# Feed-forward's middle norm moved to ScalarE with residual copies by tile; last stage's shifts and last two norms reordered

### Which function is being tuned?

```python
x = L0_attn_hidden_states                                   # (4, 256, 512) float32
x = _layernorm(x + _L0_attn_ref(x, Wq, Wkv, Wo))            # 32 heads of 16, one shared key/value head, ALiBi
x = _layernorm(x + _L0_ffn_ref(x, ln_w, gate_w, up_w, down_w))
x = _layernorm(x + _L1_attn_ref(x, weight_qkv, weight_proj))  # attention over the axis of 4, 8 kv heads x 4
x = _layernorm(x + _L1_ffn_ref(x, w_latent, dec_w, dec_b, bias))
...
def _L0_ffn_ref(x, ln_w, gate_w, up_w, down_w):
    nx = x * rsqrt(mean(square(x)) + 1e-5) * ln_w
    g, u = nx @ gate_w.T, nx @ up_w.T                       # 1792 wide
    return (silu(g) * u) @ down_w.T
...
def _L1_ffn_ref(x, w_latent, dec_w, dec_b, bias):
    w = ...                                                 # (512, 512), decoded from the latents
    return x @ w.T + bias
...
def _layernorm(x, eps=1e-05):
    return (x - mean(x)) / sqrt(var(x) + eps)               # over the 512 features
```

### What does the change do?

Between the halves of the feed-forward the moments of all four tiles come first on VectorE, then the two shifts; the norm itself is done by ScalarE, ahead of the first chunk's tanh, and VectorE copies each tile's residual as soon as that tile's bank has been read. In the last stage `shifts(0)` and `shifts(2)` move ahead of the moments behind them, and ScalarE takes tile 4's high part ahead of the norm of tiles 6 and 7. At the very end the moments of tile 6's result are taken before tile 7's result is added, and the last tile is normalised by VectorE instead of ScalarE.

```diff
@@ -932,10 +932,11 @@
         CHUNKS = 2 * NI
 
         n2, gu2 = sh.n2, sh.gu2
+        last_sb = sem("last_sb")
         fd2 = [[units(ot2[1], 1, 1), units(ot2[1], 2, 1)], [ws2[0][:], ws2[1][:]]]
         th, gated, h = (units(o, i, 1) for i in range(3))
         h2 = [[units(ot2[0], 0, 1), units(ot2[0], 1, 1)], [units(ot2[0], 2, 1), units(ot2[1], 0, 1)]]
-        tmp, pair_tmp = tiles_norm_temps(nc, ctx, "f_rms", T), tiles_norm_temps(nc, ctx, "f_ln", 2)
+        tmp = tiles_norm_temps(nc, ctx, "f_rms", T)
         s_tmp = tiles_norm_temps(nc, ctx, "s_ln", 2)
         ps_g, ps_u, ps_r = sh.ps_g, sh.ps_u, banks[:, 4:8, :]
 
@@ -948,6 +949,7 @@
         d_hi, d_lo = f_sem("d_hi"), f_sem("d_lo")
         tanh_sb, h_sb, h_hi, h_lo, r_ps = (f_sem(n) for n in ("tanh_sb", "h_sb", "h_hi", "h_lo", "r_ps"))
         w_ps, w_sb = f_sem("w_ps"), f_sem("w_sb")
+        fshift_sb = f_sem("shift_sb")
         block = ctx.enter_context(nc.Block())
 
         def tile(half, s):
@@ -1052,7 +1054,10 @@
             sp.wait_ge(ws_lo, G1)
             sp.dma_start(bias_row, bias.partition_broadcast(P)).then_inc(b_in, 16)
             for j in range(LT):
-                sp.wait_ge(out_sb, j + 1)
+                if j < LT - 1:
+                    sp.wait_ge(out_sb, j + 1)
+                else:
+                    sp.wait_ge(last_sb, 1)
                 sp.dma_start(out_view[:, j % S, j // S, :], y[j]).then_inc(y_out, 16)
             sp.wait_ge(y_out, 16 * LT)
 
@@ -1072,7 +1077,9 @@
                 nc.gpsimd.tensor_tensor(sh.xr[:, t, :], f_tile(1, t), tmp["rstd"][:, t:t + 1].broadcast_to([P, D]),
                                         ALU.mult).then_inc(xr_sb, 1)
             for i in range(T // 2):
-                f_power(i + 2, pair_tmp["ve"], pair_tmp["rstd"], 2)
+                pool.wait_ge(f_var, i + 2)
+                nc.gpsimd.tensor_tensor(jrstd[:, 2 * i:2 * i + 2], jve[:, 2 * i:2 * i + 2], sh.mhalf[:].broadcast_to([P, 2]),
+                                        ALU.pow).then_inc(f_rstd, 1)
 
             def difference(half, s):
                 nc.gpsimd.tensor_tensor(diff[half][:, s - 1, :], tile(half, s), tile(half, 0), ALU.subtract).then_inc(pdiff_sb, 1)
@@ -1179,6 +1186,10 @@
                 if half == 1:
                     n_high(half)
                     gate_up_high(first + 1, 1, pairs)
+                    for t in range(T):
+                        act.wait_ge(fshift_sb, t // 2 + 1)
+                        nc.scalar.activation(f_tile(0, t), ps_r[:, t, :], ACT.Identity, bias=jshift[:, t:t + 1],
+                                             scale=jrstd[:, t:t + 1]).then_inc(first_sb, 1)
                 chunk(first, 0, pairs)
                 gate_up_high(first + 2, 0, pairs + 1)
                 chunk(first + 1, 1, pairs)
@@ -1341,12 +1352,14 @@
                 lt_high(j)
             for j in range(S, LT):
                 normalised(j, l_tiles[j], norm_sb)
-            for j in range(S, LT):
+                if j == S + 1:
+                    lt_high(S)
+            for j in range(S + 1, LT):
                 lt_high(j)
                 if j % 2 == 1:
                     for k in (j - 5, j - 4):
                         normalised(LT + k, y[k], out_sb)
-            for k in range(S, LT):
+            for k in range(S, LT - 1):
                 normalised(LT + k, y[k], out_sb)
 
         @block.vector
@@ -1365,17 +1378,22 @@
                                                    in1=n2[0][:, kc, :].bitcast(F32), op0=ALU.mult,
                                                    op1=ALU.subtract).then_inc(nt_lo, 1)
 
-            def residual(half):
-                for t in range(T):
-                    last = nc.vector.tensor_copy(ps_r[:, t, :], f_tile(half, t))
-                last.then_inc(r_start, 1)
-
-            def norm(half):
-                for i in range(T // 2):
-                    pair = range(2 * i, 2 * i + 2)
-                    dve.wait_ge(r_ps, T * NI * (half + 1) - T + pair.stop)
-                    layer_norm_tiles(nc, own, lambda: dve.wait_ge(f_rstd, 2 * half + i + 2), pair_tmp,
-                                     [ps_r[:, t, :] for t in pair], [f_tile(half, t) for t in pair], f_var, first_sb)
+            def first_moments(i):
+                pair = range(2 * i, 2 * i + 2)
+                dve.wait_ge(r_ps, T * NI - T + pair.stop)
+                for t in pair:
+                    own.step(nc.vector.bn_stats(jstats[:, t, :], ps_r[:, t, :]))
+                own.settle()
+                for t in pair:
+                    own.step(nc.vector.bn_aggr(jmv[:, t, :], jstats[:, t, :]))
+                own.settle()
+                nc.vector.tensor_scalar_add(jve[:, 2 * i:2 * i + 2], jmv[:, 2 * i:2 * i + 2, 1], LN_EPS).then_inc(f_var, 1)
+
+            def first_shifts(i):
+                pair = slice(2 * i, 2 * i + 2)
+                dve.wait_ge(f_rstd, i + 2)
+                nc.vector.scalar_tensor_tensor(out=jshift[:, pair], in0=jmv[:, pair, 0], scalar=-1.0, in1=jrstd[:, pair],
+                                               op0=ALU.mult, op1=ALU.mult).then_inc(fshift_sb, 1)
 
             def chunk(n, e):
 
@@ -1410,7 +1428,9 @@
             last_sequence()
             chunk(0, 0)
             dve.wait_ge(r_open, 1)
-            residual(0)
+            for t in range(T):
+                last = nc.vector.tensor_copy(ps_r[:, t, :], f_tile(0, t))
+            last.then_inc(r_start, 1)
             gate_up_low(2, 0)
             chunk(1, 1)
             last_norm()
@@ -1425,9 +1445,14 @@
             chunk(NI - 1, 1)
             n_low(1)
             gate_up_low(NI + 1, 1)
-            norm(0)
-            dve.wait_ge(first_sb, T)
-            residual(1)
+            first_moments(0)
+            first_moments(1)
+            first_shifts(0)
+            first_shifts(1)
+            for t in range(T):
+                dve.wait_ge(first_sb, t + 1)
+                last = nc.vector.tensor_copy(ps_r[:, t, :], f_tile(1, t))
+            last.then_inc(r_start, 1)
             chunk(NI, 0)
             with dve.Fori(0, NI // 2 - 1) as it:
                 own.enter(it, 2)
@@ -1609,9 +1634,10 @@
             for i in range(2):
                 for s in (2 * i, 2 * i + 1):
                     add_first(0, s)
+                if i == 1:
+                    shifts(0)
                 dve.wait_ge(sum_sb, 2 * i + 2)
                 variances(i, l_tiles[2 * i:2 * i + 2])
-            shifts(0)
             shifts(1)
             for s in range(S):
                 add_first(1, s)
@@ -1624,8 +1650,8 @@
             dve.wait_ge(y_sb, R * STEPS)
             variances(2, l_tiles[4:6])
             lt_low(3)
+            shifts(2)
             variances(3, l_tiles[6:8])
-            shifts(2)
             shifts(3)
             results(0)
             lt_low(4)
@@ -1637,8 +1663,18 @@
             shifts(5)
             results(2)
             shifts(6)
-            results(3)
+            for j in (LT - 2, LT - 1):
+                result(j)
+                dve.wait_ge(res_sb, j + 1)
+                own.step(nc.vector.bn_stats(stats[:, LT + j, :], y[j]))
+            own.settle()
+            for j in (LT - 2, LT - 1):
+                own.step(nc.vector.bn_aggr(mv[:, LT + j, :], stats[:, LT + j, :]))
+            own.settle()
+            nc.vector.tensor_scalar_add(ve[:, 2 * LT - 2:], mv[:, 2 * LT - 2:, 1], LN_EPS).then_inc(var_sb, 1)
             shifts(7)
+            nc.vector.tensor_scalar(y[LT - 1], y[LT - 1], mv[:, 2 * LT - 1, 0:1], rstd[:, 2 * LT - 1:], ALU.subtract,
+                                    ALU.mult).then_inc(last_sb, 1)
 
         @block.tensor
         def _(pe):
```

### What did one profiled run look like?

The page is one execution under the profiler, slowest core; times in us unless marked ns, Lnnn a source line. Parts: engine busy times, 40 slices in busy tenths (PEclk is TensorE's granted clock), DMA queues, the critical chain, the costliest instruction groups (busy, mean ns, idle before and its releaser), DMA issues.

```text
span 913.5 us, 13827 instructions
## 1 busy us (share of the span) xinstructions
PE 847.9 (93%) x4836; PEld 699.4 (77%) x4836; DVE 620.2 (68%) x945; ACT 449.8 (49%) x1196; POOL 304.3 (33%) x239
## 2 busy tenths in 40 slices
PE   6688989897899999899999899999999999999986
PEld 5466767675688888688888788888888888888765
DVE  5778888888575446654456887675757576667885
ACT  4789989897333233333347344343434343433333
POOL 8835535455030000000036343434333333332242
PEclk9899999998999999999999999999999999999999
DMA  8000000000122332333230303020110202010002
GB/s 292 24 25 1 24 1 0 0 2 1 58 84 90 102 103 87 121 116 96 98 127 1 116 1 116 1 96 20 49 66 11 104 0 115 0 47 1 11 1 93
DMA packets 17559, 52.52 MB, mean 57 GB/s; under 512 B 3568, under 2 KB 3568, under 8 KB 15600
## 3 DMA queue, kind: packets, MB, share of 16 engines
q1 hardware_dynamic: 17520, 52.02, 16.6%
HBM read 49.91 MB, written 2.10 MB: 57 GB/s over the span
## 4 chain that ended last, share of the span: by engine, by line
PE 61%; DVE 7%; ACT 4%; issue 1%; POOL 0%; ACTq 0%; POOLq 0%; DVEq 0%
PE banks L238 19%; PE banks L239 19%; PE banks L240 19%; PE banks L1767 2%; ACT wph L1247 2%; DVE a_otl L1459 1%; DVE a_stats L1537 1%; PE banks L1663 1%; ACT a_oth L1213 1%; DVE a_sc L1455 1%; DVE banks L1370 0%; ACT a_o L1236 0%; DVE xr L1448 0%; DVE x L195 0%; PE banks L1836 0%
## 5 line engine op out<-in xcount | busy, mean ns | idle before, releaser
L400 POOL TENSOR_TENSOR a_p<-a_p,a_rinv 128x1024 f32<-128x1024 f32 x64 | 92.5, 1467 | 94.1 <-DVE a_rinv L589 94.1
L440 ACT ACTIVATE a_p<-a_sc,a_nmax 128x256 f32<-128x256 f32 (+1 forms) x256 | 112.9, 448 | 13.2 <-DVE a_nmax L583 12.0
L1383 DVE SCALAR_TENSOR_TENSOR a_o<-a_o,banks 128x512 f32<-128x512 f32 x28 | 19.2, 686 | 87.8 <-ACT a_o L1169 87.8
L238 PE MATMUL banks<-wph,a_oth 128*128 128x512 f32 x192 | 76.5, 398 | 1.1 <-issue 0.6
L1169 ACT ACTIVATE a_o<-banks 128x512 f32<-128x512 f32 x28 | 16.8, 600 | 120.6 <-PE banks L240 113.4
L1123 POOL TENSOR_TENSOR wpl<-a_p_raw,wph 128x512 fp32r<-128x512 f32 x32 | 40.3, 1298 | 107.1 <-ACT wph L1247 107.1
L239 PE MATMUL banks<-wpl,a_oth 128*128 128x512 f32 x192 | 75.9, 396 | 0.0
L240 PE MATMUL banks<-wph,a_otl 128*128 128x512 f32 x192 | 75.5, 393 | 0.0
L757 PE MATMUL banks<-ident,a_p 128*128 128x128 f32 x384 | 56.7, 286 | 8.0 <-POOL a_p L400 4.7
L1213 ACT ACTIVATE a_oth<-banks 128x512 fp32r<-128x512 f32 x48 | 28.5, 599 | 71.6 <-PE banks L1767 71.6
L757 PEld LDWEIGHTS banks<-ident,a_p 128*128 128x128 f32 x384 | 44.7, 146 | 20.3 <-issue 9.9
(11 more groups left out here) (308 smaller groups left out, 2635.4 us busy)
## 6 DMA issues: line engine op xcount, KB each, us to landing
gu_raw<-ffn SPq DMA_DIRECT2D x28, 512.0 KB, 4.1
a_q_raw<-wqkv SPq DMA_DIRECT2D x7, 1536.0 KB, 7.0
a_p_raw<-wproj SPq DMA_DIRECT2D x8, 1024.0 KB, 4.8
d_raw<-ffn SPq DMA_DIRECT2D x28, 256.0 KB, 2.7
a_xs<-hidden SPq DMA_DIRECT2D x4, 512.0 KB, 3.4
x<-hidden SPq DMA_DIRECT2D x1, 2048.0 KB, 14.3
a_q_raw<-wqkv SPq DMA_DIRECT2D x4, 384.0 KB, 3.3
out<-a_q_raw SPq DMA_DIRECT2D x6, 256.0 KB, 2.0
```

The lines of the kernel that those rows point to most:

```text
L238: nc.tensor.matmul(out, a[0], b[0], start=first, stop=False, skip_group_check=True)
L400: nc.gpsimd.tensor_tensor(p[:, c % 2, :, :], p[:, c % 2, :, :], spread(rinv[:, c % 2, t, :], 2, p.shape[-1]), ALU.mult).then_inc(done, 1)
L440: last = nc.scalar.activation(p[:, c % 2, j, :], s[:, c % 2, j, :], ACT.Exp, bias=nmax[:, c % 2, j:j + 1], accum_out=rsum[:, c % 2, t, j:j ...
```

### How long did it take before?

| what | value |
| --- | --- |
| time, median of 3 runs (lowest to highest) | 914.08 us (914.0 to 915.12) |
| the profiled execution, its own time / its span | 915.24 us / 913.5 us |
| TensorE busy | 847.9 us, 93% of the span |
| VectorE busy | 620.2 us, 68% |
| ScalarE busy | 449.8 us, 49% |
| GpSimd busy | 304.3 us, 33% |
| chain that ended last, by engine | PE 61%, DVE 7%, ACT 4%, issue 1% |
| granted TensorE clock over the span | 0.987 of full speed |

### What was expected?

The prediction took TensorE to bound the feed-forward, busy throughout except between the halves. Its terms, -3.0 us there, -2.3 us in the last stage and -1.0 us at the end, sum to -6.3 us: 907.8 us, between 906.2 and 910.5.

### Faster or slower?

Run time stayed within half a per cent, down by 0.49%.

| what | before | changed |
| --- | --- | --- |
| time, median (lowest to highest of the undisturbed executions) | 914.94 us (912.55 to 920.39) | 911.42 us (908.74 to 913.44) |
| ratio, 95% interval | | 0.9951 [0.994, 0.9963] |
| the profiled execution: its own time / its span | 915.24 us / 913.5 us | 909.59 us / 907.9 us |

The change makes the kernel faster by 0.49%, which is 4.5 us of 914.94 us (interval 3.4 to 5.5 us); the two medians lie 3.5 us apart. One of the twenty executions of the kernel before was a slow one (1065.05 us), and the ratio and the range leave it out. The two profiled executions lie 5.6 us apart; the profiled one of the changed kernel is among its shorter ones. Three lines of its page: the span, the engines' busy time (share of the span, instructions), and the chain that ended last.

The account below looks back on a forecast made before the run.

Parts of the forecast that it names:

- the largest term: Between the feed-forward's halves: norms on ScalarE and copies tile by tile remove nearly all of TensorE's 3.08 us wait, -3.0 us.
- The last stage's start: Last stage: earlier shifts bring tile 4's transposes about 2.3 us sooner, TensorE then runs nearly without a gap, -2.3 us.
- The failed step: Last stage: first norm starts about 1.7 us sooner, VectorE's queue sets the pace, third sum falls about 1 us sooner.
- The end: Kernel's end: one 0.65 us moment overlaps the last product, a 0.75 us norm runs in parallel, stores return part: -1.0 us.
- The strongest way to a slower kernel: Last stage: scattered waits leave 48 matmuls 0.43 us apart instead of 0.23 us, costing 9.6 us, near 917.4 us; slower: 0.03.

### Why was the prediction right, and where it was not?

The prediction was 907.8 us for a kernel of 914.08 us, a gain of 6.3 us: 3.0 us between the halves of the feed-forward, 2.3 us at the start of the last stage and 1.0 us at the end. Measured was a gain of 4.5 us (ratio 0.9951, interval 0.994 to 0.9963). On the 914.08 us this is 909.6 us, inside the stated 906.2 to 910.5 us; the median of the twenty executions, 911.42 us against 914.94 us, lies above that range. The direction was right, and so was the largest term. The other two were too large, and the clock, which it held to be the way to a slower kernel, seems to have taken part of the gain.

**The main cause of the gain is that TensorE's wait between the halves goes.** TensorE stood 3.08 us for the first chunk's low part, which waited on VectorE for moments, norms and four copies in a row. With the norms on ScalarE and the copies behind them tile by tile, the low part is ready before TensorE has finished the product ahead of it. The stretch fell from 13.50 us to 10.25 us, 3.25 us where 3.0 us were forecast. With this part of the change alone the kernel took 911.88 us against 915.46 us (0.9963, interval 0.995 to 0.9976), and the work behind it took as long as before. The step was right because both sides were checked: the engine that takes the norms was idle there, and TensorE was not due at the low part before 368.5 us.

**The last stage's start: 1.3 us in place of 2.3 us.** The prediction expected the third sum of the last attention product, and with it the first product with the decoded weights (the first decoded product), about 1 us sooner, and TensorE's wait of 1.14 us for tile 4's norm to go; these two make 2.1 us, where 2.3 us were counted. The second came true (the stretch from the first decoded product to the last result fell by 1.32 us in the trace). The first gave nothing: from the moments of the stage's first sum to the first decoded product it was 12.36 us before and after. The failed step is the pace of VectorE's queue: the 1 us comes out only with the second shift at its old 0.16 us. Because the first norm comes sooner, its transposes end sooner, and GpSimd begins its bias additions straight behind the power that this shift waits for; the first of them begins 0.07 us ahead of the shift, which takes 1.25 us. With the additions held back until the shifts were done, the shift took 0.16 us and the first decoded product came 1.09 us sooner in the trace. The kernel then took 908.99 us against 915.46 us, 2.4 us under the changed kernel's median, of which the trace explains the 1.09 us. By the page "SBUF — State Buffer" of the Trainium skill, section "SBUF: two separate sides", a VectorE instruction with two SBUF inputs and a GpSimd instruction that reads SBUF exclude each other, and whichever starts first holds the shared pair of ports for its whole length. The trace agrees: the shift ended at 871.48 us, and the first of the two additions, half of their 2.55 us, at about 871.4 us.

**The end: 0.6 us in place of 1.0 us.** The moment that overlaps the last product gave its 0.60 us. The second norm on VectorE gave nothing that the traces can tell: from the last shift to the end it was 4.17 us before, 4.16 us with it, and 4.19 us with both norms back on ScalarE, with the span given to 0.1 us. The first of the two last stores waits for the same norm as before (it starts 1.04 us after the shift with one norm on VectorE and with both on ScalarE), and the second is issued 0.22 us sooner, but the wait for its data is 0.2 us longer (1.9 us against 1.7 us). The reason is in the traces: from the first store's data to the end of the second's the 16 transfer (DMA) engines are full, for about 1.6 us in the kernel before (911.1 to 912.7 us) and in the changed one (905.5 to 907.1 us), at a share of 0.92 or more in every 0.2 us between. The forecast saw this and gave back 0.4 us of 1.4 us for it; it was the whole 0.75 us of the norm.

**The clock.** The strongest way to a slower kernel was named as shorter but more scattered waits that leave matmuls at half clock, with 9.6 us for 48 of them. It happens, in part of the executions and for about a dozen matmuls (2.5 us at 0.2 us each): not in the changed kernel's own trace, but in that of the changed kernel with both last norms on ScalarE, whose last stage begins alike (26.54 us from the first decoded product to the last result, in place of 24.02 us). With the last stage's part alone the kernel was slower, 919.7 us against 915.46 us; in its trace the granted clock is 0.50 (1.2 GHz) through the first decoded products, from the third of three waits of 0.61, 1.90 and 1.17 us on, and the stretch to the last result takes 26.70 us. With TensorE kept busy in those waits by transposes that nobody reads, that stretch stayed at 1.00 and took 24.24 us, and the kernel 914.69 us. In the changed kernel the same filling brought all five executions to 909.65 to 910.15 us, where twenty without it were at 908.74 to 913.44 us (median 911.42 us). Over those twenty the time goes with the granted clock of the whole span: 908.74 to 908.77 us at 0.991, 910.87 to 913.44 us at 0.985 and below. So about 1.5 us of the forecast gain went to the clock, an estimate from the two medians, whose ratios' intervals just meet. In the kernel before, the lower clock fell on TensorE's product of the last attention output, and VectorE waited 0.74 us for that product, so of the 12.36 us before up to 0.74 us are the clock's; where it falls in the new order, it falls on products that follow each other to the end of the kernel.

What stays open is which executions lose the clock: the waits have nearly the same order and lengths in runs whose traces show it and in the changed kernel, whose trace doesn't. The two parts of the change don't add either: the middle alone gains 3.4 us, the last stage alone loses 4.1 us, and together they gain 4.5 us. The last stage alone took 917.25 to 920.06 us in its five executions; the trace of the shortest shows 2.68 us and 1.63 us lost at the lower clock, and where the others lost more is not shown.

### What carries over to other kernels?

An instruction that is moved forward moves what it releases forward too: look up what that releases on the other engines, and whether it will then start beside a small instruction on the path that reads the same memory. Count a removed wait in full only where the waiting engine's next work is ready; an earlier norm on a second engine is worth next to nothing if the store of the first still goes out at the same time and fills the transfer engines. Several short waits of TensorE in a row can bring a lower clock that costs more than a reordering saves (2.68 us in one trace here, where the reordering of the last stage and the end saves 1.9 us at full clock), so price a reordering with the clock falling in the stretch behind it, and try filling the waits before judging it.

### What did the runs show of the hardware that was not expected?

With the last stage reordered and the middle as before, the granted clock fell to its lower level at the third of three waits of TensorE, of which none was longer than 1.90 us (0.61, 1.90 and 1.17 us, with 2.8 us of products and two sets of transposes between them), and stayed there from about 881 us to 887.5 us; in the changed kernel's trace the same waits, to 0.01 us, left it at 1.00. One and the same wait of 3.08 us left it at 1.00 in the trace of the kernel before and brought it to 0.66 and 0.68 over the next 5 us in two other traces. A shift of two numbers per partition on VectorE took 1.25 us in place of 0.16 us beside a GpSimd addition of 128 x 512, and went back to 0.16 us as soon as the addition stood behind it; two moments of 128 x 512 beside the same kind of addition took 1.27 us, no longer than elsewhere (1.29 us).
